# Second attention's projections in three F32R passes, and the second shared FFN with its routing ahead and in F32R

### What does this kernel compute?

```python
x = x + _L0_attn_ref(_layernorm(x), ...)
x = x + _L0_ffn_ref(_layernorm(x), ...)      # 8 experts, top 2, and a shared expert
x = x + _L1_attn_ref(_layernorm(x), ...)
x = x + _L1_ffn_ref(_layernorm(x), ...)

def _L1_attn_ref(x, weight_qkv, weight_out):     # l = 8, n = 512, e = 512, 16 heads
    qkv = jnp.einsum('lne,fe->lnf', x, weight_qkv)
    q, k, v = jnp.split(qkv, 3, axis=-1)
    ...
    attn = jnp.einsum('lnhd,mnhd->nhlm', q * SCALE, k)      # causal over the 8 positions
    attn = jax.nn.softmax(jnp.where(causal, attn, -jnp.inf), axis=-1)
    out = jnp.einsum('nhlm,mnhd->lnhd', attn, v).reshape(l, n, e)
    return jnp.einsum('lne,fe->lnf', out, weight_out)

def _L1_ffn_ref(...):     # E, K, H, F = 64, 6, 512, 192; G, KG = 8, 4; CAP = 96 slots per expert
    scores = jax.nn.sigmoid(x @ gate_w)
    # the 4 sets of 8 experts with the largest sum of their two best (score + bias), then 6 experts in them
    topk_w, topk_ids = _grouped_topk(scores, bias)
    y = _routed_moe(x, topk_w, topk_ids, w_gate, w_up, w_down)     # slots in order of the tokens
    shared = jax.nn.silu(x @ ws_gate) * (x @ ws_up) @ ws_down
    return y + shared
```

### What does the change do?

Experts of the first FFN: ScalarE and VectorE split the second attention's weights into F32R high and low parts in the last eight tiles. Second attention: each projection matmul becomes three F32R passes; ScalarE copies each transposed tile twice (rounded, and as it is), GpSimd subtracts to form the low part; the output weights are waited for only before the first output. Second shared FFN: matmuls of router, hidden layer and output in three F32R passes, routing with the weights as the stationary side and transposed back; choice of experts by match_replace and elementwise maxima rather than max_index and one-hot; logits, choice and slots run ahead of the shared FFN; two sets of slot buffers; normalising moves from VectorE to ScalarE; experts' weights are loaded one a group instead of all eight at the start. The loops over groups are written out.

```diff
 def first_ffn_experts(...):
+                for c, cols in pieces(t, r):          # scalar, last 8 tiles
+                    act.wait_ge(qkv_loaded, 16)
+                    nc.scalar.copy(wq_h[:, c, cols], w_p[:, c, cols]).then_inc(qkv_high, 1)
...
+                    dve.tensor_tensor(wq_l[:, c, cols], w_p[:, c, cols], wq_h[:, c, cols].bitcast(F32), ALU.subtract)\
+                        .then_inc(qkv_split, 1)
 def second_attention(...):
         @block.gpsimd
+            def split(ch, l):
+                n = number(ch, l)
+                pool.wait_ge(xnT_high, n + 1)
+                nc.gpsimd.tensor_tensor(xnT_l[:, l % 2, :], xnT[:], xnT_h[:, l % 2, :].bitcast(F32), ALU.subtract)\
+                    .then_inc(xnT_ready, 1)
             def chunk(ch, which):
                 for l in range(POS):
-                    if exists(*later(ch, l, STATS_LEAD)):
-                        root(*later(ch, l, STATS_LEAD))
+                    if exists(*later(ch, l, 1)):
+                        split(*later(ch, l, 1))
+                    if exists(*later(ch, l, STATS_LEAD - 1)):
+                        root(*later(ch, l, STATS_LEAD - 1))
         @block.tensor
                 for c in range(CC):
-                    ins = pe.matmul(qkv_p[:, j, :], xnT[:, l % 2, P * c:P * (c + 1)], w_p[:, c, C * j:C * (j + 1)],
-                                    start=(c == 0), stop=(c == CC - 1))
+                    rows, cols = slice(P * c, P * (c + 1)), slice(C * j, C * (j + 1))
+                    high, low = xnT_h[:, l % 2, rows], xnT_l[:, l % 2, rows]
+                    pe.matmul(out, high, wq_h[:, c, cols], start=(c == 0), stop=False)
+                    pe.matmul(out, high, wq_l[:, c, cols], start=False, stop=False)
+                    ins = pe.matmul(out, low, wq_h[:, c, cols], start=False, stop=(c == CC - 1))
...
-            pe.wait_ge(w_o_loaded, 16)
             turn_x(0, 0)
+            pe.wait_ge(qkv_split, len(QKV_PIECES))
         @block.scalar
-                nc.scalar.copy(xnT[:, l % 2, :], xp[:]).then_inc(xnT_ready, 1)
+                nc.scalar.copy(xnT_h[:, l % 2, :], xp[:])
+                if least(ch, l, 1):
+                    act.wait_ge(xnT_ready, n)
+                nc.scalar.copy(xnT[:], xp[:]).then_inc(xnT_high, 1)
 def second_ffn_shared(...):
         @block.gpsimd
             def scatter(g, at):
                 pool.wait_ge(slots_ready, g + 1)
...
                         nc.gpsimd.indirect_dma_start(
-                            table, bass.IndirectOffsetOnAxis(ap=slot_now[:, i, k:k + 1], axis=0),
-                            token_now[:, i:i + 1], None, bounds_check=SLOTS2 - 1, oob_is_err=False)\
-                            .then_inc(scattered, 16)
+                            table, bass.IndirectOffsetOnAxis(ap=slot_now[:, at, i, k:k + 1], axis=0),
+                            token_now[:, at, i:i + 1], None, bounds_check=SLOTS2 - 1, oob_is_err=False)\
+                            .then_inc(scattered[at], 16)
         @block.tensor
+            def thrice(out, lh, ll, rh, rl, start, stop):
+                pe.matmul(out, lh, rh, start=start, stop=False)
+                pe.matmul(out, lh, rl, start=False, stop=False)
+                return pe.matmul(out, ll, rh, start=False, stop=stop)
...
+            def route(g):
...
+                for c in range(CC):
+                    ins = thrice(lgT[:], wr_h[:, c, :], wr_l[:, c, :], xnT_h[:, g % 2, c, :], xnT_l[:, g % 2, c, :],
+                                 c == 0, c == CC - 1)
...
+            for c in range(CC):
+                transposes(0, c)
+            pe.wait_ge(w_split, 1)
+            route(0)
+            route_back(0)
+            for c in range(CC):
+                transposes(1, c)
+            counts(0)
+            route(1)
+            route_back(1)
+            pe.wait_ge(w_split, 5)
+            for g in range(GROUPS):
+                for m in range(3):
+                    project(g, m)
+                if g + 2 < GROUPS:
+                    transposes(g + 2, 0)
+                    transposes(g + 2, 1)
+                if g + 1 < GROUPS:
+                    counts(g + 1)
+                if g + 2 < GROUPS:
+                    transposes(g + 2, 2)
+                    transposes(g + 2, 3)
+                    route(g + 2)
+                output(g, 0)
+                output(g, 1)
+                if g + 2 < GROUPS:
+                    route_back(g + 2)
+                output(g, 2)
+                output(g, 3)
         @block.vector
             def place_slots(g):
...
-                dve.wait_ge(scattered, g * (16 * GROUP * TOP2))
-                dve.tensor_scalar(token_now[:], token_id[:, bass.ds(g * GROUP, GROUP)], 0.0, None, ALU.add)
-                dve.tensor_copy(slot_now[:], slot_top[:]).then_inc(slots_ready, 1)
+                if g > 1:
+                    dve.wait_ge(scattered[g % 2], g // 2 * SCATTERS)
+                dve.tensor_scalar(token_now[:, g % 2, :], token_id[:, GROUP * g:GROUP * (g + 1)], 0.0, None, ALU.add)
+                dve.tensor_copy(slot_now[:, g % 2, :, :], slot_top[:]).then_inc(slots_ready, 1)
...
+            for g in range(GROUPS):
+                if g + 1 < GROUPS:
+                    choose(g + 1)
+                for f in range(2):
+                    hidden(g, f)
+                    hidden_low(g, f)
+                if g + 2 < GROUPS:
+                    for c in range(CC):
+                        take_x(g + 2, c)
+                if g + 1 < GROUPS:
+                    place_slots(g + 1)
+                for i in range(GROUP):
+                    add_output(g, i)
+                if g + 3 < GROUPS:
+                    statistics(g + 3)
```

More of the change, by code:

```diff
@@ L1195, in least, with pieces @@
             return not isinstance(t, int) or number(t, r) >= k
+        def pieces(t, r):
+            last = isinstance(t, int) and t == TURNS1 - 1
+            return [(c, slice(C * j, C * (j + 1))) for c, j in QKV_PIECES[2 * r:2 * r + 2]] if last else []
         block = ctx.enter_context(nc.Block())
@@ L1370, in tile @@
                     take_y(*before)
+                for c, cols in pieces(t, r):
+                    dve.wait_ge(qkv_high, QKV_PIECES.index((c, cols.start // C)) + 1)
+                    dve.tensor_tensor(wq_l[:, c, cols], w_p[:, c, cols], wq_h[:, c, cols].bitcast(F32), ALU.subtract)\
+                        .then_inc(qkv_split, 1)
             turns(dve, tile)
@@ L1411, in second_attention @@
         xn = sb("d_xn", [P, XN_RING, C])
-        xnT = sb("d_xnT", [P, 2, C])
+        xnT = sb("d_xnT", [P, C])
+        xnT_h, xnT_l = (sb(f"d_xnT_{n}", [P, 2, C], F32R) for n in "hl")
         q = sb("d_q", [P, Q_RING, C])
@@ L1520, in _ @@
                 load(0, l)
+            for s in finished:
+                sp.sem_clear(s)
             chunks(sp, chunk)
@@ L1808, in second_ffn_shared @@
         ps = lambda name, shape: ctx.enter_context(nc.psum_tensor(name, shape, F32))
[L1810 to L1813, removed]
+        H2B = H2 - P
+        TOP_SENT = 8 - TOP2
+        SET_SENT = 8 - TOP_SETS
+        wu_h, wu_l = (sb(f"e_wu_{n}", [P, CC, 3 * P], F32R) for n in "hl")
+        wr_h, wr_l = (sb(f"e_wr_{n}", [P, CC, P], F32R) for n in "hl")
+        wd_h, wd_l = (sb(f"e_wd_{n}", [P, 2, C], F32R) for n in "hl")
+        xt = sb("e_xt", [P, E_X_GROUPS * GROUP, C])
+        w_route = sb("e_wroute", [P, CC, P])
         bias_all = sb("e_bias", [P, E2])
@@ new lines, in _ @@
+            for f, (rows, at) in enumerate(HALF):
+                sp.dma_start(sil[rows, at, :], ws_down[P * f:min(P * (f + 1), H2), :]).then_inc(w_loaded, 16)
+            sp.wait_ge(set_up, SET_UP)
+            sp.dma_start(table.rearrange("(e s) one -> e (s one)", e=E2), empty[:]).then_inc(rows_set, 16)
+            zeros = weight_rows[0:CAP, :, :].rearrange("p i e -> p (i e)")
+            for k in range(2):
+                half = slice(C // 2 * k, C // 2 * (k + 1))
+                sp.dma_start(xs[TOKENS:ROWS2, half], zeros).then_inc(rows_set, 16)
+                sp.dma_start(out[TOKENS:ROWS2, half], zeros).then_inc(rows_set, 16)
@@ L1960, in _, with scatter @@
             nc.gpsimd.memset(carrier[:], 0.0).then_inc(set_up, 1)
-            pool.wait_ge(rows_set, 48)
+            pool.wait_ge(rows_set, 16 * (1 + ZERO_DMAS))
             pool.wait_ge(set_up, SET_UP)
-            def turn(g):
+            def scatter(g, at):
                 pool.wait_ge(slots_ready, g + 1)
@@ L1984, in _ @@
+                            token_now[:, at, i:i + 1], None, bounds_check=SLOTS2 - 1, oob_is_err=False)\
+                            .then_inc(scattered[at], 16)
+            scatter(0, 0)
+            scatter(1, 1)
+            with pool.Fori(1, GROUPS // 2) as n:
+                scatter(2 * n, 0)
+                scatter(2 * n + 1, 1)
+            for at in range(2):
+                pool.wait_ge(scattered[at], GROUPS // 2 * SCATTERS)
         @block.tensor
         def _(pe):
-            def bank_free(u, g):
```

(156 more changed lines are left out.)

372 lines of the change are left out of this document (177 added, 195 removed).

### What does the profiler show before the change?

The page is one execution under the profiler, slowest core; times in us unless marked ns, Lnnn a source line. Parts: engine busy times, 40 slices in busy tenths (PEclk is TensorE's granted clock), DMA queues, the critical chain, the costliest instruction groups (busy, mean ns, idle before and its releaser), DMA issues. The chain is left out here.

```text
span 2865.2 us, 36632 instructions
## 1 busy us (share of the span) xinstructions
PE 2499.9 (87%) x11409; PEld 1496.4 (52%) x11410; DVE 1402.6 (49%) x2794; ACT 761.6 (27%) x1457; POOL 865.0 (30%) x1206
## 2 busy tenths in 40 slices
PE   6999999995999968999996999999489983888886
PEld 4666666663777754444443444444234441666664
DVE  5666666665444422222222879687556662222222
ACT  4554545543332311111112222222122220111110
POOL 1211211110112123555541112020027766444443
PEclk9999999997999989999998999999678876899988
DMA  2000000003344436555552010100443210799985
GB/s 103 1 30 29 29 29 29 15 16 125 89 88 96 94 49 176 89 92 91 88 85 63 30 37 30 37 30 17 149 143 92 84 56 17 195 245 257 253 239 108
DMA packets 137432, 252.61 MB, mean 88 GB/s; under 512 B 34320, under 2 KB 43536, under 8 KB 137360
## 3 DMA queue, kind: packets, MB, share of 16 engines
q1 hardware_dynamic: 79376, 120.94, 14.8%
q0 software_dynamic: 35584, 64.69, 12.4%
q10 hardware_dynamic: 22400, 66.07, 7.6%
HBM read 167.66 MB, written 83.98 MB: 88 GB/s over the span
## 5 line engine op out<-in xcount | busy, mean ns | idle before, releaser
L1577 PE MATMUL d_qkv_p<-w_p,d_xnT 128*128 128x512 f32 x736 | 332.3, 596 | 0.0
L1301 PE MATMUL c_up<-w,c_xgT 128*128 x576 | 272.6, 596 | 1.6 <-ACT c_xgT L1328 1.6
L414 ACT ACTIVATE a_w<-a_sc,a_shift 128x256 f32<-128x256 f32 (+3 forms) x512 | 229.1, 534 | 146.4 <-PE a_sc L327 144.1
L1972 POOL DMA_INDIRECT table<-e_token_now,e_slot_now x192 | 207.0, 1078 | 62.5 <-issue 62.5
L1577 PEld LDWEIGHTS d_qkv_p<-w_p,d_xnT 128*128 128x128 f32 x736 | 136.1, 192 | 148.9 <-issue 148.9
L257 POOL TENSOR_TENSOR a_carrier<-a_shift 128x1 f32<-128x1 f32 x128 | 41.8, 327 | 520.0 <-ACT a_w L414 520.0
L1596 PE MATMUL d_op<-d_wo,d_aoT 128*128 128x512 f32 x256 | 125.9, 638 | 39.4 <-ACT d_aoT L1661 39.4
L1301 PEld LDWEIGHTS c_up<-w,c_xgT 128*128 128x128 f32 x576 | 104.2, 192 | 106.8 <-issue 106.8
L1286 PE MATMUL c_yp<-w,c_hT 128*128 x288 | 137.2, 599 | 7.3 <-DMA w<-in_w_down_dram 6.3
L2376 PE MATMUL f_yp<-wd_ring,f_hT 96*96 96x512 f32 x256 | 135.9, 658 | 0.9 <-DVE f_hT L2452 0.9
L2460 DVE TENSOR_SCALAR f_y<-f_yp,f_xg 96x512 f32<-96x512 f32 x64 | 47.8, 747 | 167.7 <-PE f_yp L2376 124.8
(11 more groups left out here) (301 smaller groups left out, 5307.5 us busy)
## 6 DMA issues: line engine op xcount, KB each, us to landing
wg_ring<-in_w_gate_dram ACTq DMA_DIRECT2D x56, 384.0 KB, 4.2
wu_ring<-in_w_up_dram ACTq DMA_DIRECT2D x56, 384.0 KB, 5.5
wd_ring<-in_w_down_dram ACTq DMA_DIRECT2D x56, 384.0 KB, 6.9
x<-a_xt SPq DMA_DIRECT2D x8, 1024.0 KB, 4.3
b_xt<-x SPq DMA_DIRECT2D x8, 1024.0 KB, 5.5
rows<-b_xn SPq DMA_DIRECT2D x8, 1024.0 KB, 5.3
x<-b_xt SPq DMA_DIRECT2D x8, 1024.0 KB, 10.3
d_xt<-x SPq DMA_DIRECT2D x32, 256.0 KB, 2.7
```

The costliest lines, as they stand in the source:

```text
L414: nc.scalar.activation(w[:, s % W_RING, r, P * kc:SEQ], sc[:, r, P * kc:SEQ], ACT.Relu, bias=shift[:], scale=ATTN_SCALE).then_inc(sc_taken, 1)
L1301: ins = pe.matmul(up[:, p, :], xgT[:, p, P * c:P * (c + 1)], w13[:, bass.ds(e * CC + c, 1), :].rearrange("p a f -> p (a f)"), start=(c == ...
L1577: ins = pe.matmul(qkv_p[:, j, :], xnT[:, l % 2, P * c:P * (c + 1)], w_p[:, c, C * j:C * (j + 1)], start=(c == 0), stop=(c == CC - 1))
L1972: nc.gpsimd.indirect_dma_start(table, bass.IndirectOffsetOnAxis(ap=slot_now[:, i, k:k + 1], axis=0), token_now[:, i:i + 1], None, bounds_c ...
```

### How fast was the old version?

| what | us |
|---|---|
| median of 3 runs | 2857.21 |
| profiled execution, its own time | 2867.99 |
| its span | 2865.2 |
| TensorE busy | 2499.9 (87%) |
| VectorE busy | 1402.6 (49%) |
| ScalarE busy | 761.6 (27%) |
| GpSimd busy | 865.0 (30%) |

### What happened to the run time?

The edit saved 3.7% of the run time.

The changed kernel took 2756.64 us (median of 4 runs, 2744.54 to 2760.05) against 2860.38 us before in the same comparison: a ratio of 0.9629, 95% interval 0.9591 to 0.9667. The profiled execution took 2760.05 us, its span is 2758.3 us, 106.9 us less than before.

The account below looks back on a forecast made before the run. The prediction took TensorE and VectorE in turn to bound the second attention, and GpSimd's scatters the second shared FFN. It summed 2857 - 27 - 53 = 2777 us, said 2775, range 2730 to 2815 us.

Parts of the forecast that it names:

- The attention, forecast at 27 us: Second attention: F32R passes relieve TensorE of some 55 us over 92 projections; half, 27 us, counted as gain.
- The half: Second attention: VectorE, its work untouched, becomes the limit in each chunk's second half, so 27 of some 55 us count.
- GpSimd as the limit of the shared FFN: Second shared FFN: once slots arrive, GpSimd's scatters and issue limit at 33.7 us a group; F32R passes gain nothing more.
- The first slots, forecast 30 us earlier: Second shared FFN: router before the shared FFN, without its weight loads in front, brings first slots about 30 us earlier.
- The waits for later slots, forecast at most of 22.6 us: Second shared FFN: routing ahead removes most of GpSimd's 22.6 us of waits for the seven other slots.
- GpSimd's 270 us stay: Second shared FFN: 192 scatters of 207.0 us plus 62.5 us of issue, 270 us in all, keep their time.
- forecast of 53 us for the FFN: Second shared FFN: most of 22.6 us of later waits plus first slots about 30 us earlier gives about 53 us.
- a risk, with more copies on VectorE: Subtractions delay attention, scatters grow by a third as VectorE copies more: 30 and 90 us, near 2875 us; slower 0.05.

### Why was the prediction right, and where it was short?

The main cause of the measured gain is the second shared FFN, which became 71.5 us shorter (391.5 to 320.0 us), because GpSimd's chain of 192 scatters into the table, which the expert stage waits for, starts 36.9 us earlier and runs 38.4 us shorter, less some 4 us between the last scatter and the table's read. With the attention's half of the change undone and the FFN's kept, the kernel still took only 0.9733 of the time before, and the FFN's stage stayed at 316.5 us. The forecast of 2775 us was 18 us above the measured 2756.64.

- **The attention, forecast at 27 us, measured at 28.0 in its stage and about 30 us in the total.** The step was: 55 us taken off TensorE, half of it kept, since VectorE, whose work is untouched, takes over as the limit late in each chunk of eight positions. The relief came as forecast: TensorE's busy time in the stage fell by 57.1 us (469.8 to 412.7). But late in a chunk VectorE was the limit before already (busy for 57.2 of 59.1 us in the second chunk), and its work wasn't untouched: with GpSimd's subtraction beside it that part of the chunk took 63.4 us, and 59.1 again with the subtraction left out, which made the whole stage 9.0 us shorter. Early in that chunk TensorE is busy throughout, and that part fell from 64.2 to 56.0 us. So this chunk gained only 3.9 of its 13.2 us of relief; the stage's start and its last chunk brought 15.4 of the 28.0 us. The half had no sum behind it, and that it came out is luck. Taking a third of the passes off as well (two a projection, TensorE's busy time 67.6 us less) shortened the stage by only 22.0 us and left VectorE busy for 93 of 100 us.
- **GpSimd as the limit of the shared FFN: right.** The step was that the F32R passes gain nothing there. From the first slots to the issue of the last scatter the changed kernel takes 256.5 us, of which scatters and issue are 249.6 and waits for later slots 5.6. With f32 matmuls in place of the passes the stage was 6.8 us longer and GpSimd waited 7.8 us longer for later slots; so the passes gain about 7 us, by delivering these sooner. TensorE's busy time rose by only 12.3 us in that run, so it doesn't show how far TensorE is from being the limit.
- **The first slots, forecast 30 us earlier, measured 36.9: the size nearly right, by luck, as most of it has another reason.** The step laid it to taking the router before the shared FFN, "without its weight loads in front". The loads that mattered were those of the routed experts: with seven experts' loads put back ahead of the first store of normalised rows, and the order of routing left as changed, first slots came 23.3 us later and the stage was 22.8 us longer. VectorE had waited 27.9 us for that store, because the next group's rows are normalised into the buffer that it reads. The remaining 13.6 us are read from the traces alone: before, the first counts stood on TensorE behind the output's 16.1 us, and the statistics waited 15.5 us for the shared weights (8.1 us after, for the rows only). This smaller part is the forecast's own reason.
- **The waits for later slots, forecast at most of 22.6 us: 17.0 us.** They went from 22.6 to 5.6 us.
- **The failed step: "GpSimd's 270 us stay".** They became 249.6 us (190.9 us of scatters and 58.7 of issue), 19.9 us less, and this is the term that was missing from the forecast of 53 us for the FFN. A scatter takes 0.97 us when left alone, in both traces (median 972 ns). Before, it took up to 2.5 us while VectorE ran a long instruction with both inputs in SBUF, the one-hot over 1536 columns (1.76 us) or the addition of the output over 2048 (2.29 us): the 14 scatters issued under these two took 18.7 us too long. The change has removed the one; the other became four that read one input from PSUM, and the 20 scatters issued under those took no more than 0.99 us. With two such instructions a group added to the changed kernel, the scatters' mean went from 994 to 1106 ns, 21.4 us in sum, and the stage grew by 11.9 us. That the forecast saw VectorE and GpSimd hinder each other here only as a risk, with more copies on VectorE, had the sign wrong: the change took long instructions away.

What stays open: 13.1 us of the span's difference fall in the second experts, which the change doesn't touch. Over eight traces with the same code there it took between 420.6 and 433.7 us, and 433.4 in the one with the new FFN behind the old attention, so it isn't put down to the FFN. The two traces with the old attention are the longest two, by 1.8 us; whether the attention has a part in it wasn't tested.

### What carries over to other kernels?

Before pricing a faster matmul, find the chain that the next stage waits for; here it was GpSimd's scatters, and what counted was when the first could start and what held each one up. Bulk loads for a later stage, put ahead of a small store whose buffer the first work needs again, cost 23 us here, which the wait for that store showed; hand them out one a step. When work is taken off an engine, cut the stage where the limit changes, and count the relief only where that engine is busy throughout: windows of 100 us mixed the two parts of a chunk here and hid that VectorE was the limit in one of them already.

### What did the runs show of the hardware?

- A VectorE instruction with two inputs in SBUF holds up an indirect DMA of GpSimd until it ends: 2.02 to 2.97 us for 0.97 in the 16 scatters issued under added instructions of 2.29 us, and 2.34 us under a one-hot of 1.76 us. A reduction of 2.77 us with one input added nothing (14 scatters), nor did an addition of 0.69 us with one input in SBUF and one in PSUM (20 scatters, 971 to 989 ns). The Trainium skill, "SBUF — State Buffer", section "Who interferes with whom", states that a VectorE instruction with two SBUF inputs contends with a GpSimd instruction that reads SBUF, and that the one that issues first keeps the shared port for its whole length; the trace agrees where VectorE issued first, and where a scatter did (2090.21 us) VectorE's pair kept its 4.61 us. The same section says that a probe did not show a DMA stalled by such an instruction; with the indirect DMAs of this kernel the runs differ (mean 994 to 1106 ns with two added a group), and the measurement decides.
- It goes the other way too: with GpSimd's subtraction of 512 columns (1257 ns at least, 4456 at most) in the stage, VectorE's eight instructions over 1536 columns took 2586 ns on average for 1758, while those over 4096 columns kept their 4426 ns.
- The granted TensorE clock of the attention fell as TensorE got gaps: 0.97 before (1700 to 1800 us), 0.90 after, 0.85 with two passes. In the timeline of the changed kernel the eight records of an output took 5.49 us after a gap of 7.60 us, and 3.60 us without one; the granted clock was 0.67 over the first and 1.00 over the second. So behind a gap the first of them ran at the lower of the two levels, 1.2 GHz, and part of what the passes save is given back there.

```profile
1637.60 5.49 PE L1637 MATMUL d_op<-d_wo,d_aoT 128*128 128x512 f32 x8 [7.60 <-ACT d_aoT L1705]
...
1674.77 3.60 PE L1637 MATMUL d_op<-d_wo,d_aoT 128*128 128x512 f32 x8
```
